# Ten unread matmuls on TensorE between the layers of a graph network

**Profiler page.** One profiled execution on the slowest core, in us unless ns is written; L12 is line 12 of the kernel. 1 busy time (PEld: TensorE's weight loads), 2 busy tenths in 40 slices (PEclk: granted clock), 3 DMA queues, 4 the chain that ended last, 5 costly groups with the idle time before them and its releaser, 6 DMA issues.

```text
span 3880.2 us, 111299 instructions
## 1 busy us (share of the span) xinstructions
PE 3285.0 (85%) x22476; PEld 2783.0 (72%) x22476; DVE 2889.9 (74%) x9239; ACT 1690.9 (44%) x3970; POOL 2733.2 (70%) x3016
## 2 busy tenths in 40 slices
PE   7999885999988888788888788887888887888885
PEld 6999884999767666577667566676666775666763
DVE  4656667888778888677777677788677777777776
ACT  2444442555644444344444344444344444344445
POOL 4777773777677777577777577776677776677773
PEclk9989997999999999899999899999999999999997
DMA  6999993999655555355555355554455554555553
GB/s 212 305 297 315 303 302 114 327 332 331 226 155 160 159 160 164 114 159 159 161 162 163 117 159 159 161 161 145 134 157 162 160 158 131 153 158 158 159 161 99
DMA packets 402652, 724.71 MB, mean 187 GB/s; under 512 B 72624, under 2 KB 215786, under 8 KB 402071
## 3 DMA queue, kind: packets, MB, share of 16 engines
q0 software_dynamic: 119312, 326.14, 29.5%
q1 hardware_dynamic: 252103, 311.90, 25.7%
q10 hardware_dynamic: 30784, 82.59, 5.5%
HBM read 612.28 MB, written 108.07 MB: 186 GB/s over the span
## 4 chain that ended last, share of the span: by engine, by line
PE 18%; DMA 16%; issue 12%; DVE 12%; POOL 9%; DVEq 4%; SPq 2%; ACT 2%; ACTq 0%; POOLq 0%
DMA xg<-gcn_table,src_idx 15%; POOL xg L1153 9%; PE ps L1226 7%; PE ps L1217 5%; DVE ring_a L1410 4%; DVE sums_den L1426 3%; PE ps L1209 2%; PE ps L1237 2%; DVEq L207 2%; SPq L1091 2%; DVE S L1402 1%; ACT ring_b L1288 1%; DVE sums_den L1452 1%; DVE sums_den L1439 0%; PE ps L1188 0%
## 5 line engine op out<-in xcount | busy, mean ns | idle before, releaser
L1153 POOL DMA_INDIRECT xg<-gcn_table,src_idx x2045 | 1950.5, 954 | 688.6 <-issue 444.2
L1226 PEld LDWEIGHTS ps<-S,ring_b 128*128 128x128 f32 x8320 | 1168.9, 194 | 822.0 <-ACT ring_b L1288 454.1
L1288 ACT ACTIVATE ring_b<-ring_a,dinv_src 128x256 f32<-128x256 f32 x2080 | 1056.5, 508 | 1535.4 <-DVE ring_a L1410 1524.8
L1226 PE MATMUL ps<-S,ring_b 128*128 128x128 f32 x8320 | 1387.6, 290 | 376.9 <-ACT ring_b L1288 206.8
L1217 PE MATMUL ps<-conv,attr_in 128*128 128x256 f32 x4160 | 1262.9, 387 | 2.1 <-DVE bwd_max L1340 2.1
L1426 DVE TENSOR_TENSOR sums_den<-sums_den,ps 128x256 f32 x2080 | 863.2, 415 | 231.8 <-PE ps L1226 170.4
L1410 DVE TENSOR_TENSOR ring_a<-ps,xg 128x256 f32<-128x256 f32 x2045 | 858.6, 420 | 200.7 <-DMA xg<-gcn_table,src_idx 174.1
L1402 DVE TENSOR_SCALAR S<-iota_f,dst_rel 128x128 f32<-128x128 f32 x2080 | 638.5, 307 | 81.1 <-issue 74.0
L1217 PEld LDWEIGHTS ps<-conv,attr_in 128*128 128x128 f32 x4160 | 645.8, 196 | 4.5 <-DVE bwd_max L1340 3.7
L821 POOL TENSOR_TENSOR xg<-xg,ex_rows 128x256 f32<-128x256 f32 x416 | 243.1, 616 | 133.5 <-DMA xg<-x_l_stash 110.9
L569 PE MATMUL ps<-conv,sums_den 128*128 128x128 f32 x1664 | 312.1, 283 | 0.0
(11 more groups left out here) (214 smaller groups left out, 3072.8 us busy)
## 6 DMA issues: line engine op xcount, KB each, us to landing
attr_in<-attr_T SPq DMA_DIRECT2D x520, 256.0 KB
sums_den<-xr_table SPq DMA_DIRECT2D x416, 128.0 KB
xg<-x_l_stash SPq DMA_DIRECT2D x104, 512.0 KB, 5.5
stage<-gcn_table SPq DMA_DIRECT2D x3092, 1.0 KB
xg<-gcn_table,src_idx POOLq DMA_INDIRECT x2045
x_l_stash<-xg ACTq DMA_DIRECT2D x52, 512.0 KB
x_l_stash<-sums_den ACTq DMA_DIRECT2D x52, 512.0 KB
attr_T<-attr_out ACTq DMA_DIRECT2D x104, 256.0 KB, 5.0
```

What stands on the lines that cost most here:

```text
L1153: pool.indirect_dma_start(xgd[:, c, :] if l else xg[:, c, :], None, gcn_table if l else gcn0_table, bass.IndirectOffsetOnAxis(ap=src_idx[: ...
L1226: last = nc.tensor.matmul(o[:, a * P:a * P + P], ring_b[:, c % RING, a * P:a * P + P], S[:, c % RING, :], start=True, stop=True)
L1288: nc.scalar.activation(ring_b[:, c % RING, :], ring_a[:, c % RING, :], ACT.Relu, scale=dinv_src[:, ds(k * NC + c, 1)]).then_inc(c_msg, 1)
```

**Old kernel.**

| | us |
|---|---|
| time, median of 3 runs | 3900.68 |
| lowest and highest | 3891.14, 3901.27 |
| the profiled execution | 3881.91 |
| its span in the profile | 3880.2 |
| PE busy in it | 3285.0 (85%) |
| DVE busy | 2889.9 (74%) |
| POOL busy | 2733.2 (70%) |
| ACT busy | 1690.9 (44%) |

**Reference program.**

```python
h = input_feature
for l in range(L):                                   # L = 5
    xl = h @ W[l] + b[l]
    ee = edge_attr @ We[l] + be[l]
    msg = norm * jax.nn.relu(xl[row] + ee)
    agg = jnp.zeros_like(xl).at[col].add(msg)
    conv = agg + jax.nn.relu(xl + root[l]) / deg[:, None]
    mean = conv.mean(axis=0)
    var = conv.var(axis=0)
    hbn = (conv - mean) * jax.lax.rsqrt(var + BN_EPS) * gamma[l] + beta[l]
    if l < L - 1:
        hbn = jax.nn.relu(hbn)
    h = hbn + h
```

**Change tried.** For each layer but the first, PE waits until the second mean of the layer before is written, and then does ten matmuls of the identity with the first half of W of layer 0, 256 columns wide, into PSUM bank 7, which nobody reads. The table tiles follow them in PE's order. Beside this, the zeroing of last_rows on POOL moves to an earlier block of the program, so that its semaphore and SP's wait for it go.

```diff
--- before.py
+++ after.py
@@ -241,7 +241,7 @@
         bat_T, bat_copy = ring_sem("bat_T", NG), ring_sem("bat_copy", 2)
         bat_out = [ring_sem(f"bat_out{i}", 16) for i in range(2)]
 
-        bc_mm, bc_copy, last_blank = sem("bc_mm"), sem("bc_copy"), sem("last_blank")
+        bc_mm, bc_copy = sem("bc_mm"), sem("bc_copy")
         ln_T, ln_rd, ln_part, ln_xb, ln_z, ln_st, ln_var, ln_sd, ln_rs, ln_norm, ln_back, ln_out = [
             sem(n) for n in ("ln_T", "ln_rd", "ln_part", "ln_xb", "ln_z", "ln_st", "ln_var", "ln_sd", "ln_rs",
                              "ln_norm", "ln_back", "ln_out")]
@@ -710,6 +710,7 @@
                 nc.gpsimd.memset(acc[:], 0.0)
                 nc.gpsimd.memset(dinv_b[:, 0:NP], 1e-16)
                 nc.gpsimd.memset(tiles[:, 0, :, :], 0.0)
+                nc.gpsimd.memset(stage[:, 1, 0:GW], 0.0)
 
             @block.vector
             def _(dve):
@@ -1090,8 +1091,6 @@
                     def fetch_row(number, to, r, done):
                         sp.dma_start(to[r:r + 1, 0:width], table[ds(number, 1), 0:width]).then_inc(done, 16)
 
-                    if l == 0:
-                        sp.wait_ge(last_blank, 1)
                     found = numbers_at(slice(SPANS * P, SPANS * P + TAIL))
                     for r in range(TAIL):
                         fetch_row(found[r], last_rows, r, last_rows_in)
@@ -1117,7 +1116,6 @@
 
             @block.gpsimd
             def _(pool):
-                nc.gpsimd.memset(last_rows, 0.0).then_inc(last_blank, 1)
                 for l in range(L):
                     if l == 0:
                         def biased(t):
@@ -1189,6 +1187,12 @@
                                                 W_all[:, a, :], start=(a == 0), stop=(a == HALVES - 1))
                     last.then_inc(t_mm, 1)
 
+                def keep_busy(l):
+
+                    pe.wait_ge(bn_mean, HALVES * (l - 1) + 2)
+                    for i in range(10):
+                        nc.tensor.matmul(ps[BANKS - 1][:, 0:D], ident[:], W_all[:, 0, :], start=True, stop=True)
+
                 staggered([(6, turn), (1, back), (0, first_tables)])
                 pe.wait_ge(t_row, of(TT - 1))
                 for g in range(CG):
@@ -1201,6 +1205,8 @@
                     last.then_inc(bc_mm, 1)
 
                 for l in range(L):
+                    if l > 0:
+                        keep_busy(l)
                     for t in range(TT if l else 0):
                         if t % 4 == 0:
                             wait_group(pe, l, t // 4)
```

**Forecast.** At each of four layer boundaries the end was taken to wait on PE's 25 table tiles, which start at half clock. Winning 1.8 us at each, 7.2 us in all, gave 3893 us, between 3883 and 3902.

**Outcome.** The kernel needs nearly the same time, 0.23% less.

| | before | after |
|---|---|---|
| median, us | 3894.77 (7 runs) | 3886.96 (7 runs) |
| lowest to highest, us | 3890.98 to 3901.27 | 3880.11 to 3889.88 |
| ratio to before, 95% interval | | 0.9977 [0.9966, 0.9987] |
| profiled execution, us | 3881.91 | 3889.88 |

The kernel is 0.23% faster by this ratio, some 9 us (3894.77 x 0.0023), with an interval of 5 to 13 us; the two medians lie 7.8 us apart. Three of the seven runs of before are those known ahead of the prediction; the other four lie between 3890.98 and 3898.33 us, all above the changed kernel's. The two profiled executions stand the other way round: that of before was shorter than each of the seven timed runs, that of after longer than the six others. Their spans can't be subtracted; the stretch of a boundary can.

The account below looks back on a forecast made before the run.

Parts of the forecast that it names:

- The cost of the ten lies in idle time: On PE ahead of the first tile: five slow and five fast matmuls take 6.5 us, ending at 1601.5, before 1601.86.
- The forecast of the other side: At each boundary the clock rises only with the tiles; first tile 1.7 us late, giving 3908 us; slower had 0.06.
- The size of a slow start: The 25 table tiles take 23.93 us, against 21.6 at full clock: the slow start costs 2.3 us per boundary.
- What DVE holds back: Row addition waits behind DVE's addition to hT, ending 1605.47; tile 4 starts near 1605.9, while four fast tiles end 1605.3.
- 1.8 us won per boundary: From tile 4's start, 21 tiles end at 1624.0 against 1625.8: 1.8 us per boundary, four times 7.2 us, 0.19%.
- The saving carries through: Behind each boundary the next layer's gathers start that much earlier, so the 1.8 us reach the end.
- The moved memset and the dropped wait: Both parts of the change were said to lie off the path; no size was given.
- No difference above 0.3%: Verdict on the whole kernel: same 0.70, faster 0.24, slower 0.06, as three times of before spread over 10 us.

**Why the prediction was right, and which term of its sum was off.**

The prediction was 3893 us with a range of 3883 to 3902, a gain of 1.8 us at each of four boundaries, 7.2 us in all, as the table tiles that begin each layer would no longer start on a slow clock. Measured were 3886.96 us, 0.23% under the kernel before (ratio 0.9977 [0.9966, 0.9987]). The direction and the mechanism held; one term of the sum, what a boundary wins, was mis-sized against the trace that it was read from. The forecast time was 6 us too high for another reason: it was counted from 3900.68 us, the median of three runs, and seven runs of the kernel before gave 3894.77. That the forecast gain agrees with the timed 9 us (5 to 13) is in part luck, as the two profiles show 1.40 us per boundary and not 1.8.

The main cause, with times counted from the start of DVE's first pass over acc at a layer's end: ahead of the tiles PE stood idle for 14.6 us, and they began at a granted clock of 0.50, which is 1.2 GHz. With ten unread matmuls close ahead of them they begin at 1.00, 2.4 GHz. They end at 36.47 us instead of 37.75 to 37.98, and the gathers of the next layer start 1.36 us earlier on average, four times. The same ten matmuls without the rest of the change brought the gain (ratio 0.998 [0.9969, 0.9991]); the rest without the matmuls brought none (1.000 [0.999, 1.001]); and the same ten with 9.0 to 10.3 us of idle time between them and the tiles brought none (1.000 [0.9991, 1.0009]), with the tiles at 0.50 again. The Trainium skill, TensorE: Matmul & The Clock Gate, section "What's actually happening", says of the two levels that the throttled one is the default and activity releases it; the trace agrees, with 0.50 behind the idle time and 1.00 after the unread matmuls.

Point by point:

- **The cost of the ten lies in idle time.** Forecast were 6.5 us, ending 0.4 us ahead of the first tile, with a clock that rises after 4.5 us of work. They took 6.33 to 6.82 us, the clock reached 1.00 3.6 to 4.6 us behind their start, and in no boundary of the changed kernel did the first tile start more than 0.01 us later than before. The margin was thin: with the ten matmuls alone put into the kernel before they once took 7.18 us, and the first tile came 0.2 us late. The forecast of the other side, a clock that rises only with the tiles, so that the ten last 8.6 us and cost 1.7 us per boundary, 7 us in all, did not come.
- **The size of a slow start.** Forecast were 2.3 us, 23.9 against 21.6. With thirty matmuls ahead, when nothing else held them up, the tiles took 21.75 us; so it was 2.1 us in the profile of before (23.89 on average). It isn't the same in every execution: with the matmuls left out of the changed kernel the tiles took 23.99 to 24.42 us, a slow start of 2.2 to 2.7 us. Their clock reached 1.00 4.4 to 5.3 us behind the first tile, against 3.7 to 4.4 in the profile of before; the slow start is about half of that stretch in each of these eight boundaries.
- **What DVE holds back.** Four tiles fill the four PSUM banks; the fifth needs a bank that DVE frees only behind its addition to hT. It was forecast to start at 18.0 us, and started at 18.1. This is the place where part of the gain stops: 22.47 instead of 21.75 us.
- **The step that missed: 1.8 us won per boundary.** The trace of before against that of after gives 1.40. The last 21 tiles were forecast to end at 36.1 us and ended at 36.47: they were priced by their spacing of 0.86 us, which leaves out the end of the last matmul (18.37 us measured, 21 x 0.86 = 18.1), and the fifth started 0.1 us later. Against the two variants whose tiles also start slowly, the change without its matmuls and the change with them early, whose tiles end at 38.19 and 38.30 us on average, 1.72 and 1.83 us are won. Over four boundaries the traces thus give 5.6 to 7.3 us.
- **The saving carries through.** With thirty matmuls in place of ten the next layer's first gather came 6.44 us later than before per boundary, 25.8 in all, and the kernel took 24 us (18 to 29) longer than before. The moved memset and the dropped wait were forecast to lie off the path, and alone they changed nothing (1.000 [0.999, 1.001]).
- **No difference above 0.3%.** This was called the likeliest verdict, with 0.70. It held by the measured 0.23%, though the interval reaches 0.34%. The timed gain of 9 us (5 to 13) covers the 5.6 to 7.3 of the traces; whether the 2 or 3 us between are more than spread is open. The gathers' loops behind the boundaries, summed over four layers, took 2073 to 2082 us in the profiles of the six kernels (before, changed, and four variants), in no order with the change: the shortest and the longest both had the ten matmuls. That spread, and 8.6 us that arise before the first of the ten matmuls runs, make the one profiled execution of the changed kernel 8 us longer than that of before.

**What to carry to other kernels.**

When a burst of matmuls on the chain starts behind a long idle time of PE, read the granted clock of its first microseconds: the half-clock stretch times one half is what a few unread matmuls can give back at most (here some 4.2 us, so 2.1 us, of which 1.40 came), if the engine has idle time right ahead of the burst and a signal in it to start from. They must end when the burst is ready: 9 us too early, and the clock has fallen again; too many, and each one costs its whole time (twenty more put the first tile off by 8.1 to 9.0 us here, 0.43 us each). Then look for who comes second in that stretch, since a producer or consumer that the slow clock had hidden takes its share of the gain.

**What the runs showed of the hardware.**

The rise of the clock is not at a fixed distance from PE's first matmul. In one execution of the kernel before with the ten unread matmuls alone, the granted clock reached 1.00 3.0 us behind the first of them at the first boundary and 5.3 us behind it at the second, and the ten took 6.01 and 7.18 us. The section of the Trainium skill named above (TensorE: Matmul & The Clock Gate, "What's actually happening") says that the transition point varies and depends on where in the window that the chip watches the first matmul lands. The trace agrees that it varies, with those numbers; what it depends on, no run here shows.

The gaps of 0.2 to 0.8 us between the unread matmuls and the tiles did not bring the clock down: in the gap of 0.79 us it stayed at 1.00, and the tiles behind it took the same 3.72 us for the first four and ended at 36.47 us as elsewhere. Idle time of 9.0 to 10.3 us did bring it down to 0.50. Between the two lengths no run here was made.
